# Normalised gate kernel: ScalarE statistics over two tiles in a pass, a chain of four steps, 33 kept tiles

## The edit

- A ScalarE pass sums two tiles at once (two buffers as one strided operand), so a pair of tiles takes one pass for the sums and one for the squares. The passes go to the steps of phase 0, 1 and 2 of each set of four, none to phase 3, and follow the squared sum of a set; before, they went to all steps, and one came ahead of the squared sum and one between the two pieces. Each pass waits for the one before.
- The chain of a set has four steps: the inverse comes one step later than the root, the fit one later still. The factor is held in the buffer of the variance, so the variance waits for the pieces of the set before. Everything behind the chain comes one step later.
- 18 tiles of an image have their statistics on VectorE, 46 on ScalarE. For the first image it stays 42 and 22. The hand-back of four tiles to ScalarE in the second plan is gone.
- 33 tiles are kept and 31 are read again. Loads of statistics tiles are ordered one step ahead of their use, not two, with a gap of 0.6 steps and not 0.64.

```diff
--- before.py
+++ after.py
@@ -24,21 +24,21 @@
 ROWS = SPLIT * PARTS
 BANK = 512
 BUFFERS = 50
-KEPT = 34
+KEPT = 33
 KEPT_FIRST = 8
 KEPT_UNTIL = 42
 
 PIVOT_STEP = 0
 STATS_UNTIL = 58
-STATS_DVE = 24
+STATS_DVE = 18
 FIRST_DVE = 42
 FILL_STEPS = 6
 FILL_DVE_UNTIL = 3
-GIVEN_BACK = 4
-CHAIN_STEPS = 3
+ACT_PHASES = (0, 1, 2)
+CHAIN_STEPS = 4
 
 LAG_VAR = SPLIT
-LAG_ROOT, LAG_FIT = LAG_VAR + 1, LAG_VAR + 2
+LAG_ROOT, LAG_INVERSE, LAG_FIT = LAG_VAR + 1, LAG_VAR + 2, LAG_VAR + 3
 
 LAG_SPREAD = LAG_VAR + CHAIN_STEPS
 LAG_FACTOR = LAG_SPREAD + 1
@@ -46,10 +46,10 @@
 LAG_STORE = LAG_SPREAD + 3
 NORM_LEAD = 1
 LEAD = 3
-STATS_LEAD = 2
+STATS_LEAD = 1
 STORE_STEPS = 2
 DROP_STEPS = 2
-LOAD_GAP = 0.64
+LOAD_GAP = 0.6
 
 
 CONST_COLS = {"group_avg": P, "sum_rows": ROWS + 32, "rows_bc": 1, "rows_c": 1, "norm_eps": 1, "gn_eps": 1}
@@ -80,7 +80,7 @@
     return const, pick.reshape(P, -1).astype(mybir.dt.np(BF16)), np.eye(P, dtype=np.float32)
 
 
-def plan_statistics(slots, dve, until, free_phases):
+def plan_statistics(slots, dve, until, free_phases, act_phases):
 
 
 
@@ -90,11 +90,16 @@
     for d in range(dve - 1):
         step = places[d * len(places) // (dve - 1)]
         begun.append((step, "dve", [step]))
-    passes = 2 * (slots - dve)
-    at = [PIVOT_STEP + 1 + p * (until - PIVOT_STEP - 1) // passes for p in range(passes)]
-    begun += [(at[p] + 0.5, "act", at[p:p + 2]) for p in range(0, passes, 2)]
+    passes = slots - dve
+    free = [t for t in range(PIVOT_STEP + 1, until) if t % SPLIT in act_phases]
+    at = [free[p * len(free) // passes] for p in range(passes)]
+    begun += [(at[p] + 0.5, "act", at[p:p + 2]) for p in range(0, passes, 2) for _ in range(2)]
     begun.sort()
     return Plan(begun)
+
+
+
+ORDER = [(p + 36) % BUFFERS for p in range(BUFFERS)]
 
 
 class Places:
@@ -122,7 +127,7 @@
         self.span = span
         self.buffer = {}
         for k in range(len(kept)):
-            self.put(("stats", drops + k), k)
+            self.put(("stats", drops + k), ORDER[k])
         for s in streamed:
             self.put(("stream", s), min(self.free("stream", s), key=lambda p: self.room(p, ("stream", s))[0]))
         for i in range(drops):
@@ -156,7 +161,7 @@
         return before, after
 
     def free(self, kind, i):
-        found = [p for p in range(BUFFERS) if min(self.room(p, (kind, i))) >= 0]
+        found = [p for p in ORDER if min(self.room(p, (kind, i))) >= 0]
         assert found, (kind, i, self.span[kind, i])
         return found
 
@@ -176,19 +181,11 @@
             yield other, -int((start - o_start) // self.slots) if other != tenant else 1
 
 
-def plan_filling(plan, until, latest, given_back):
-
-
-
-    later = [i for i, engine in enumerate(plan.engine) if engine == "dve" and plan.begin[i] > 2 * until]
-    back = {later[(2 * k + 1) * len(later) // (2 * given_back)] for k in range(given_back)}
-
-    def turned(i, engine, steps):
-        if engine == "act" and steps[-1] < until:
-            return None, "dve", [min(steps[0], latest)]
-        return (None, "act", [steps[0], steps[0]]) if i in back else (None, engine, steps)
-
-    return Plan([turned(i, engine, steps) for i, (engine, steps) in enumerate(zip(plan.engine, plan.steps))])
+def plan_filling(plan, until, latest):
+
+
+    return Plan([(None, "dve", [min(steps[0], latest)]) if engine == "act" and steps[-1] < until else (None, engine, steps)
+                 for engine, steps in zip(plan.engine, plan.steps)])
 
 
 class Plan:
@@ -198,11 +195,17 @@
         self.steps = [steps for _, _, steps in begun]
         self.index = [self.engine[:i].count(e) for i, e in enumerate(self.engine)]
         self.bn_slots, self.act_slots = self.engine.count("dve"), self.engine.count("act")
-
-    def at(self, step, engine):
-
-        return [(i, p) for i, steps in enumerate(self.steps) if self.engine[i] == engine
-                for p, t in enumerate(steps) if t == step]
+        act = [i for i, engine in enumerate(self.engine) if engine == "act"]
+        self.pairs = [tuple(act[a:a + 2]) for a in range(0, self.act_slots, 2)]
+
+    def at(self, step):
+
+        return [i for i, steps in enumerate(self.steps) if self.engine[i] == "dve" and step in steps]
+
+    def passes_at(self, step):
+
+        return [(a, which) for a, (i, _) in enumerate(self.pairs)
+                for which, t in enumerate(self.steps[i]) if t == step]
 
 
 def norm_gate_kernel(nc, x, w, bias, const, pick, ident, out):
@@ -215,10 +218,10 @@
     drops = slots - KEPT
     assert slots * SLOT == pixels
 
-    plan = plan_statistics(slots, STATS_DVE, STATS_UNTIL, range(3, SPLIT))
-    first_plan = plan_statistics(slots, FIRST_DVE, STATS_UNTIL, range(SPLIT))
+    plan = plan_statistics(slots, STATS_DVE, STATS_UNTIL, (3,), ACT_PHASES)
+    first_plan = plan_statistics(slots, FIRST_DVE, STATS_UNTIL, range(SPLIT), range(SPLIT))
     assert len(plan.begin) == len(first_plan.begin) == slots
-    second_plan = plan_filling(plan, FILL_STEPS, FILL_DVE_UNTIL, GIVEN_BACK)
+    second_plan = plan_filling(plan, FILL_STEPS, FILL_DVE_UNTIL)
     places = Places(slots, kept_slots, streamed_slots, plan)
 
     def plan_of(n):
...
@@ -264,7 +267,7 @@
         piece = sb("piece", [P, CHUNK], BF16)
         pieces = sb("pieces", [P, 2, CHUNK], BF16)
 
-        factor = sum_sq
+        factor = var
 
         sums_ps = ps("sums_ps", [P, 2, BANK // CHUNK, CHUNK])
         small_ps = sums_ps[:, 0, 0, 0:P]
@@ -325,7 +328,7 @@
         piece_b_done = sem("piece_b_done")
         pieces_done = sem("pieces_done")
 
-        SUM_SQ_AFTER = 1
+        SUM_SQ_AFTER = 0
         GN_STEPS = 18
         GN_STEP = slots - 6
 
@@ -404,7 +407,7 @@
                 if of.engine[i] == "dve":
                     sp.wait_ge(bn_done, bn_before(n) + (of.index[i] + 1))
                 else:
-                    sp.wait_ge(act_done, act_before(n) + 2 * (of.index[i] + 1))
+                    sp.wait_ge(act_done, act_before(n) + 2 * (of.index[i] // 2 + 1))
 
             def wait_buffer_free(tenant, b):
 
@@ -498,7 +501,7 @@
 
             def period(b, own, before, nxt):
                 for step in steps(own, before, nxt):
-                    root_of = set_behind(step, LAG_ROOT, b, own, before)
+                    root_of = set_behind(step, LAG_INVERSE, b, own, before)
                     fit_of = set_behind(step, LAG_FIT, b, own, before)
                     if (s := behind(step, -NORM_LEAD, own, before, nxt)) is not None:
                         norm(b, step, s, own)
@@ -522,16 +525,18 @@
 
             def statistics(n, step, of, count):
 
-                for i, which in todo[:count]:
-                    data = wait_stats_data(act, n, i)
-                    a = of.index[i]
+                for a, which in todo[:count]:
+                    for i in of.pairs[a]:
+                        wait_stats_data(act, n, i)
+                    low, high = sorted(places.buffer["stats", i] for i in of.pairs[a])
                     if a == 0 and which == 0:
                         act.wait_ge(bn_done, bn_before(n) + 1)
                     done = 2 * a + which
-                    if n > 0 or done >= 2:
-                        act.wait_ge(act_done, act_before(n) + (done - 1))
-
-                    nc.scalar.activation(unused[:, which, :], data, (ACT.Identity, ACT.Square)[which], bias=pivot_of(of),
+                    if n > 0 or done >= 1:
+                        act.wait_ge(act_done, act_before(n) + done)
+
+                    nc.scalar.activation(unused[:, :, :], tiles[:, low:high + 1:high - low, :],
+                                         (ACT.Identity, ACT.Square)[which], bias=pivot_of(of),
                                          scale=-1.0, accum_out=act_sums[:, which, a:a + 1]).then_inc(act_done, 1)
                 del todo[:count]
 
@@ -586,7 +591,7 @@
                 of = plan_of(b + 1)
                 for step in steps(own, before, nxt):
                     if nxt:
-                        todo.extend(of.at(step, "act"))
+                        todo.extend(of.passes_at(step))
                     if own:
                         act.wait_ge(normed, b * slots + step + 1)
                         if before or step >= 2:
@@ -604,7 +609,6 @@
                     if (done := set_behind(step, LAG_FIT, b, own, before)) is not None:
                         act.wait_ge(factor_done, done)
                         nc.scalar.activation(piece[:, :], factor[:, :], ACT.Identity, scale=at["rows_bc"]).then_inc(piece_a_done, 1)
-                        statistics(b + 1, step, of, 1)
                         act.wait_ge(rest_done, done)
                         nc.scalar.activation(piece[:, :], factor[:, :], ACT.Identity, scale=at["rows_c"]).then_inc(piece_b_done, 1)
                     if (done := set_behind(step, LAG_VAR, b, own, before)) is not None:
@@ -640,8 +644,8 @@
                 dve.wait_ge(bn_done, bn_before(n) + of.bn_slots)
```

(14 more changed lines are left out.)

## The program it belongs to

```python
def _gn(v, G=32, eps=1e-5):            # per image, over groups of 4 channels
    m, s = mean(g), var(g)             # over channels of the group and all pixels
    return (g - m) / sqrt(s + eps)

def _L0_conv_ref(x, W, b):             # x is _gn(x) here
    u = mean(x, axis=1)                # per pixel, over the 128 channels
    s = sqrt(var(x, axis=1, ddof=1))
    n_x = (x - u) / (s + 1e-6)
    n_x = einsum('bchw,oc->bohw', n_x, W) + b
    return x * n_x

out = x + _L0_conv_ref(_gn(x), W, b)
```

## Where the time went without the edit

| | before |
|---|---|
| time, median of 3 runs | 1874.91 us (1874.62 to 1876.18) |
| profiled execution, its own time | 1874.49 us |
| its span in the profile | 1872.7 us |
| TensorE busy (matmul) | 1694.3 us, 90% |
| VectorE busy | 1694.4 us, 90% |
| ScalarE busy | 1481.5 us, 79% |
| GpSimd busy | 1456.2 us, 78% |
| moved by DMA | 667.33 MB, 356 GB/s on average |
| ScalarE statistics, one pass and its read of the accumulator | 1134 ns and 187 ns, 560 of each |
| VectorE, inverse and fit of a set | 948 ns and 0.56 us |

### One profiled run, no edit

The page is one execution under the profiler, slowest core; times in us unless marked ns, Lnnn a source line. Parts: engine busy times, 40 slices in busy tenths (PEclk is TensorE's granted clock), DMA queues, the critical chain, the costliest instruction groups (busy, mean ns, idle before and its releaser), DMA issues.

```text
span 1872.7 us, 67650 instructions
## 1 busy us (share of the span) xinstructions
PE 1694.3 (90%) x28706; PEld 917.6 (49%) x28706; DVE 1694.4 (90%) x2000; ACT 1481.5 (79%) x2634; POOL 1456.2 (78%) x1684
## 2 busy tenths in 40 slices
PE   0079999999999999999999999999999999999998
PEld 0045555555555555555555555555555555555553
DVE  5678898999989998999989999899999999888887
ACT  5689997888878887898879889788887988744442
POOL 0068788888888888888888887888887888888885
PEclk9999999999999999999999999999999999999999
DMA  9989999999999999999999999999999999854775
GB/s 375 409 315 362 369 366 336 394 391 399 365 330 416 383 396 349 356 414 384 385 339 396 396 391 374 326 409 390 392 354 356 416 376 391 302 214 183 271 267 219
DMA packets 183037, 667.33 MB, mean 356 GB/s; under 512 B 20560, under 2 KB 20944, under 8 KB 182736
## 3 DMA queue, kind: packets, MB, share of 16 engines
q1 hardware_dynamic: 109008, 394.54, 57.3%
q10 hardware_dynamic: 73728, 268.47, 35.7%
HBM read 394.49 MB, written 268.44 MB: 354 GB/s over the span
## 4 chain that ended last, share of the span: by engine, by line
PE 59%; DVE 15%; DMA 7%; issue 6%; POOL 5%; ACT 4%; SPq 2%; ACTq 0%; POOLq 0%; DVEq 0%
PE proj_ps L768 35%; PE sums_ps L756 14%; PE factor_ps L742 11%; DVE scaled L667 5%; DMA tiles<-x 4%; DVE bn L712 4%; DVE bn L713 4%; DMA out<-tiles 3%; SPq L432 2%; POOL tiles L477 2%; DVE tiles L681 2%; POOL tiles L466 1%; ACT unused L534 1%; ACT squares L594 1%; POOL sum_sq L491 0%
## 5 line engine op out<-in xcount | busy, mean ns | idle before, releaser
L768 PE MATMUL proj_ps<-scaled,w_t 128*32 128x512 f32 x8192 | 985.0, 598 | 0.1
L477 POOL TENSOR_SCALAR tiles<-tiles,columns_sb 128x1024 f32<-128x1024 f32 x512 | 575.6, 1124 | 225.6 <-DVE tiles L681 221.3
L681 DVE SCALAR_TENSOR_TENSOR tiles<-proj_ps,columns_sb,tiles 128x1024 f32<-128x1024 f32 x512 | 643.5, 1257 | 70.8 <-PE proj_ps L768 69.4
L534 ACT ACTIVATE unused<-tiles,bn 128x1024 uint8<-128x1024 f32 x560 | 635.1, 1134 | 0.0
L466 POOL TENSOR_SCALAR tiles<-tiles,columns_sb 128x1024 f32<-128x1024 f32 x512 | 618.5, 1208 | 14.8 <-DMA tiles<-x 13.8
L667 DVE TENSOR_TENSOR scaled<-tiles,factor_ps 128x1024 f32<-128x1024 f32 x512 | 619.0, 1209 | 9.6 <-PE factor_ps L742 5.5
L594 ACT ACTIVATE squares<-tiles 128x1024 f32<-128x1024 f32 x512 | 537.6, 1050 | 68.8 <-PE sums_ps L756 32.2
L756 PEld LDWEIGHTS sums_ps<-tiles,const_sb 128*32 128x32 f32 x8192 | 245.0, 110 | 310.5 <-issue 264.6
L768 PEld LDWEIGHTS proj_ps<-scaled,w_t 128*32 128x32 f32 x8192 | 213.5, 109 | 360.6 <-issue 306.5
L742 PE MATMUL factor_ps<-pieces,pick_sb 128*128 128x128 bf16 x4096 | 317.3, 220 | 69.5 <-DVE scaled L667 53.0
L756 PE MATMUL sums_ps<-tiles,const_sb 128*32 128x128 f32 x8192 | 318.8, 273 | 7.4 <-ACT squares L594 7.1
(11 more groups left out here) (58 smaller groups left out, 769.4 us busy)
## 6 DMA issues: line engine op xcount, KB each, us to landing
tiles<-x SPq DMA_DIRECT2D x752, 512.0 KB, 8.9
out<-tiles ACTq DMA_DIRECT2D x512, 512.0 KB, 7.1
const_sb<-const SPq DMA_DIRECT2D x1, 86.0 KB, 2.0
scaled<-w SPq DMA_DIRECT2D x1, 64.0 KB, 2.1
scaled<-ident SPq DMA_DIRECT2D x1, 64.0 KB, 2.1
pick_sb<-pick SPq DMA_DIRECT2D x1, 8.0 KB, 1.8
columns_sb<-bias SPq DMA_DIRECT2D x1, 0.5 KB, 2.1
```

Of the source, the lines that this page charges most:

```text
L477: nc.gpsimd.tensor_scalar(place(s), place(s), 1.0, out_shift[:, 0:1], ALU.mult, ALU.add).then_inc(finished, 1)
L534: nc.scalar.activation(unused[:, which, :], data, (ACT.Identity, ACT.Square)[which], bias=pivot_of(of), scale=-1.0, accum_out=act_sums[:, ...
L681: nc.vector.scalar_tensor_tensor(out=place(s), in0=proj_ps[:, s % 2, :], scalar=gate_shift[:, 0:1], in1=place(s), op0=ALU.add, op1=ALU.mul ...
L768: mm = nc.tensor.matmul(proj_ps[q:q + 32, s % 2, h:h + BANK], w_t[:, q:q + 32], scaled[:, s % 2, h:h + BANK], start=True, stop=True)
```

## A guess before measuring

TensorE was taken to set the pace from 140 us on, with DMA capping the gain. VectorE waits -32, fit +18, pieces -9, start and end +3 made -20 us and a little more: 1853 us, range 1836 to 1874.

## Timing with the edit

Run time stayed within half a per cent, down by 0.45%.

| | before | changed |
|---|---|---|
| time, median of 6 runs each | 1874.76 us (1873.70 to 1877.85) | 1867.16 us (1864.63 to 1868.80) |
| ratio to before, 95% interval | | 0.9955 (0.9943 to 0.9967) |
| span of the profiled execution | 1872.7 us | 1863.5 us |

What follows compares the result with a forecast made beforehand.

Steps and rivals of the forecast that it cites:

- the longer chain and the factor split without a pass in it should take most of the 11 us for the pieces: TensorE's 9 waits for factor pieces between 140 and 1600 us, 11.0 us together, mostly go: -9 us in the sum.
- six of nine waits go in each period, 32 us: TensorE's waits for VectorE's product: double steps fall from 9 to 3, saving six waits of 0.77 us in seven periods.
- gives 18 back: Fit of 0.56 us beside statistics on VectorE loses about 2.5 us a period, 18 us of the gain.
- About level: ScalarE's load per period: 80 passes, 106 us, become 46 double passes of an estimated 2.0 + 0.19 us, 101 us.
- Loads as a cap: DMA caps the gain: 159 tiles a period want 200 us at 416 GB/s, against 199 for 158.
- Start and end: One step more at the end and a later first pair cost 3 us.
- seven equal periods: The six saved waits and the fit's loss were each counted alike in all seven batch periods.
- The way to the other side: Statistics wait for data, ScalarE's passes delay squares: 2 us more a period than gained, 1890 us; slower had chance 0.09.

## Afterwards

### Why the prediction was wrong

Forecast were 1853 us, 22 us less than before, in a range of 1836 to 1874; the kernel took 1867.16 us against 1874.76, 7.6 us less. The direction was right and the time lies in the range, but the gain is a third of what was forecast.

Steps are numbered 0 to 63 in each image, and a set of four steps shares one chain that works out the factor; its last link splits the factor into pieces on ScalarE and GpSimd, and TensorE spreads them. A "doubled step" is the fourth step of a set that holds two tiles of VectorE's statistics. What TensorE loses at a step is its time between two spreads beyond the 3.28 us that it needs.

**The main cause.** The change takes waits for VectorE away and puts others in their place, because of how ScalarE's longer passes lie in the steps. In each image three steps (1, 20 and 38) hold two ScalarE passes of 2.0 us. After two of them ScalarE is late for the pieces, and TensorE loses 0.74 us at step 24 and 1.68 us at step 40. With the second of these passes cut to 64 columns of each tile the kernel took 1856.92 us, 10 us less than the changed kernel: step 24 lost nothing and step 40 lost 0.91 us. TensorE's waits for the pieces from 140 to 1600 us, 11.0 us before the change and 20.9 us after it, were 6.1 us then.

**The step that failed: "the longer chain and the factor split without a pass in it should take most of the 11 us for the pieces".** Forecast for the pieces were -9 us, measured +10 us. Two things were wrong in it. I looked for passes inside the split and not ahead of it. ScalarE runs its program in order, and after two passes in step 20 it got to the first piece at 826.94 us, 2.3 us after the fit was ready. And I took the 11 us for something that ScalarE's passes cause. In the kernel before, 8.8 of them are six waits of 1.46 us, one in each image at the spread of step 63, where no statistics are left to do; the other three stand at step 59. VectorE and ScalarE work there on the scale of the next image (start us, us, engine, line; in brackets the idle time before and who ended it):

```profile
307.47 0.16 DVE L649 RECIPROCAL gn<-gn 128x1 f32<-128x1 f32 x1 [2.24 <-ACT gn L571]
...
308.86 0.40 ACT L606 ACTIVATE piece<-sum_sq,const_sb 128x128 bf16<-128x128 f32 x1
...
311.32 0.62 PE L742 MATMUL factor_ps<-pieces,pick_sb 128*128 128x128 bf16 x8 [1.46 <-POOL pieces L496]
```

With four steps in the chain that wait is gone, and with three steps put back alone it is there again. But it was not a gain: in the changed kernel TensorE waits at the same place 0.97 us for VectorE's product, and 0.56 us for it and about 0.45 us for the squares two steps earlier. The boundary of two images lost 2.8 us before and loses 3.2 us now. So the term was worth nothing at the boundary, and steps 24, 40 and 56 brought new waits for the pieces.

**Step 56.** This part of the new waits, 0.9 us a period, follows GpSimd's wait for a late second load; with these loads cut to half their columns it was gone and the kernel took 1858.68 us, 7 us less than the changed kernel.

**The doubled steps of VectorE.** The step was that six of nine waits go in each period, 32 us, of which the fit, now in the same step as the statistics, gives 18 back. The first half is right. The give-back was put too high: two of the doubled steps cost 0.91 and 1.36 us in place of 0.83, and the third 0.91 once ScalarE was out of the way; the steps with a single tile cost nothing. The forecast used 0.56 us for the fit; it took 0.45 us before and 0.66 us after the change. The net was forecast as -14 us. TensorE's waits for VectorE's product from 140 to 1600 us fell from 50.9 to 23.0 us, by 28 us, and of the 23.0 only 13.6 lie at doubled steps, nearly all the rest at the boundary of two images. This gain wasn't all there to be taken: at step 40 a wait for the pieces took the place of the wait for VectorE. With the second VectorE tile of the doubled steps cut short only 7 us were won, as ScalarE's lateness stood right behind it, and with both engines' second items cut short 20 us (1845.76 us).

**ScalarE's load.** "About level" was right: 46 passes of 1.99 + 0.19 us make 100 us an image against 80 x (1.13 + 0.19) = 106. It was the wrong question, since the sum says nothing of the order. The difference of the two passes, 1991 - 1134 = 857 ns for 1024 more columns, is 0.837 ns a column, so two single passes cost 0.28 us and one 0.19 us read of the accumulator more than a double one. The Trainium skill, "Vector Engine (DVE) Microarchitecture Reference", section "Measured stream behaviour on trn2", gives ScalarE 0.833 ns a column and a fixed cost per instruction; by that slope this case's passes agree.

**Loads as a cap.** The step was that 159 tiles a period want 200 us at 416 GB/s and cap the gain. It held more than its place in the sum said, which gave it no term at all. GpSimd's waits for loads from 340 to 1600 us rose from 9.0 us before the change to 23.4 us, and to 34.6 us with both second items cut short, where step 56 lost 1.4 us a period and not 0.9. The Trainium skill, "Perfetto Trace Analysis", section "Roofline", puts the ceiling of one core's 16 DMA engines at about 435 GB/s, above its share of HBM with both cores busy; the busiest stretches of 20 us here, on one core, reach 418 GB/s.

**Start and end.** One step more at the end and a later first pair were put at 3 us, and that was about right. The first spread came 3.3 us later, at 118.8 us; from the last image's first spread to the end the changed kernel took 213.7 us and the kernel before 214.3.

**The first period was not looked at by itself.** The forecast took seven equal periods. From the first image's first spread to the second's the changed kernel took 218.6 us and the kernel before 223.1, 4.5 us more; in each of the next five periods the gain was 1.3 us. Some 4 us of the 4.5 are the four tiles that the old plan handed back to ScalarE for the second image, as three passes in one step: with those passes cut short in the kernel before, it took 1870.09 us against 1874.06, and 218.6 us from spread to spread.

**The way to the other side** ("ScalarE's 2.2 us passes push the squares out", "statistics wait for data") named a true mechanism in part: TensorE's waits for the squares came new, 2.9 us. What the passes would have cost without the fourth step was larger: with the chain of three steps put back alone the kernel took 1933.49 us, since VectorE waited 149.5 us for a root that stood behind a pass.

What stays open: nothing was tried on the boundary of two images, which costs 0.4 us more than before. The fourth step alone on the kernel before has no time, as its plan, with 33 tiles kept, found no free buffer for one of the statistics tiles. And the 33 kept tiles and the later loads were never put back alone, so their share in GpSimd's waits for loads isn't known; a shorter transfer into a buffer that came free late would land earlier too.

### What to carry to other kernels

When short links of a chain share an in-order engine with long filler instructions, place the fillers by step and count the ones ahead of each link: an engine that was only 79% busy made a link 2.3 us late, since one step held two fillers. A wait taken off one engine is worth only what the next engine's lateness leaves: read for each step who would be second, and cut both in one experiment before putting a price on either. Before a wait in the profile gets a cause, look at which steps it stands: 8.8 of 11 us that seemed to belong to a filler stood at step 63 of each image, where no filler runs. And split a time by the repeated pieces of the program, the first of them apart, before one mean per period is multiplied by seven.

### What the runs showed of the hardware

ScalarE's activation over two buffers as one strided operand, 2048 float32 columns with a sum, took 1991 ns, and the read of the accumulator behind it 0.19 us as after 1024 columns. From 402 ns at 128 columns, for another ScalarE instruction without a sum, and 1134 ns at 1024 the slope is 0.817 ns a column, and by it 2048 would take 1971 ns. By this estimate the jump between the buffers costs little, some 20 ns; no pass over 2048 columns in one piece was run to compare.

Near the start of the changed kernel TensorE was idle for 2.82 us, since the squares stood behind a pass over two tiles, and then took 1.08 us for the 16 matmuls that take 0.62 us later. Its timeline there:

```profile
110.54 0.62 PE L762 MATMUL sums_ps<-squares,const_sb 128*32 128x128 f32 x16
113.98 1.08 PE L762 MATMUL sums_ps<-tiles,const_sb 128*32 128x128 f32 x16 [2.82 <-ACT squares L599]
...
117.77 1.08 PE L762 MATMUL sums_ps<-squares,const_sb 128*32 128x128 f32 x16
...
120.25 0.61 PE L762 MATMUL sums_ps<-squares,const_sb 128*32 128x128 f32 x16
```

The changed kernel's windows there (busy us and instructions of PE, PEld, DVE, ACT and POOL, then clock, DMA share, GB/s) show the granted clock at 0.51, about the lower of the two levels of 1.2 and 2.4 GHz, in the stretch with the slow matmuls:

```profile
105.00:110.00 5.00, 4.31 (x124) 3.54 (x116) 3.83 (x8) 4.15 (x6) 4.85 (x5) 1.00 0.97 324
110.00:115.00 5.00, 2.10 (x52) 1.77 (x56) 2.44 (x4) 4.94 (x8) 2.67 (x4) 0.80 0.93 339
115.00:120.00 5.00, 4.00 (x68) 2.84 (x64) 0.73 (x3) 4.46 (x8) 2.25 (x4) 0.51 1.03 410
```

In the kernel before TensorE waited 0.84 us at that place, the granted clock stayed at 1.00 from 105 to 120 us, and the same 16 matmuls behind the wait took 0.65 us. The very first matmuls after the long idle time, at 102.8 us, took 1.08 us in both kernels, though the row of 100 to 105 us shows 1.00 in both, so this column doesn't show every slow stretch. What the slow matmuls cost is part of the 3.3 us by which the first spread is later; it wasn't measured alone.
